# Norm statistics of the first twelve tiles reduced by GpSimd during the load, and the first product started channel chunk by channel chunk

## The edit

The statistics are reduced in two sets. `AHEAD` = 12: the first twelve tiles (144 of 192 columns, 48 of 64 groups) are worked out by GpSimd once VectorE has released them; TensorE's sums for them stand behind the weight transposes, ScalarE gives their mean, root and variance and adds up over their groups with `accum_out`, and VectorE takes one reciprocal for them after tile 13's statistics. After the last tile VectorE works on the other 48 columns (16 groups). The batch variance of the two sets is joined about a pivot, the mean over the first set: the sum of squares of all values less the pivot, less the square of the sum over 64. Then step 0 of the first tile is normalised, compared and multiplied chunk by chunk in the order 1, 2, 0. The numbers of matmuls without use go from (12, 4, 12, 10) to (12, 3, 8, 8).

```diff
+AHEAD = G - 4
-BUSY = (12, 4, 12, 10)
+BUSY = (12, 3, 8, 8)
+FIRST_CHUNKS = (1, 2, 0)
...
@@ ScalarE
+            act.wait_ge(ahead_sums, 1)
+            act.activation(gn_away[:, 0:AT], psum[:, GN_BANK - 2, 0:AT], ACT.Copy, scale=-1.0 / C).then_inc(ahead_away, 1)
+            act.wait_ge(ahead_sums, 2)
+            act.activation(gn_rstd[:, 0:AT], psum[:, GN_BANK - 1, 0:AT], ACT.Sqrt, scale=0.25 / C, bias=eps[:, 0:1]
+                           ).then_inc(ahead_root, 1)
+            act.activation(gn_var[:, 0:AT], psum[:, GN_BANK - 1, 0:AT], ACT.Identity, scale=0.25 / C, bias=eps[:, 0:1]
+                           ).then_inc(ahead_root, 1)
+            act.wait_ge(ahead_y, 1)
+            for k in range(KC):
...
+                act.activation(accum_out, by_chunk(mu[:, ahead])[:, :, k], ACT.Copy, accum_out=y_sum[:, k:k + 1]
+                               ).then_inc(ahead_y_sum, 1)
+            act.wait_ge(ahead_q, 1)
+            for k in range(KC):
...
+                act.activation(accum_out, by_chunk(tmp_a[:, ahead])[:, :, k], ACT.Copy,
+                               accum_out=ahead_squares[:, k:k + 1]).then_inc(ahead_q_sum, 1)
...
@@ VectorE, in the loop over tiles
+                        if g == AHEAD + 1:
+                            dve.wait_ge(ahead_root, 2)
+                            dve.reciprocal(gn_rstd[:, 0:AT], gn_rstd[:, 0:AT]).then_inc(ahead_inverse, 1)
@@ VectorE, behind the loop: mu_b, m2_b, a_b, b_b hold 48 columns, where mu, m2, tmp_a, tmp_b held 192
+            link(dve.tensor_tensor(mu_b, st[:, 1, :], st[:, 4, :], ALU.add))
             dve.sem_inc(gn_sums, 1)
+            link(dve.tensor_tensor(a_b, st[:, 1, :], st[:, 4, :], ALU.subtract))
+            link(dve.tensor_tensor(a_b, a_b, a_b, ALU.mult))
+            link(dve.tensor_tensor(m2_b, st[:, 2, :], st[:, 5, :], ALU.add))
+            link(dve.scalar_tensor_tensor(out=m2_b, in0=a_b, scalar=PN / 4.0, in1=m2_b, op0=ALU.mult, op1=ALU.add))
             dve.wait_ge(gn_sums, 2)
...
+            newton_rsqrt(rstd_b, var_b, tmp_b_groups, 1)
...
-            link(dve.tensor_tensor(by_chunk(mu), by_chunk(mu), over_chunks(gn_rstd), ALU.mult))
-            link(dve.tensor_reduce(bn_sum, mu.rearrange("p (s k) -> p k s", k=KC), AX.X, ALU.add))
-            link(dve.tensor_tensor(gn_tmp, gn_rstd, gn_rstd, ALU.mult))
-            link(dve.scalar_tensor_tensor(out=by_chunk(tmp_a), in0=over_slots(bn_sum), scalar=-1.0 / (G * T),
-                                          in1=by_chunk(mu), op0=ALU.mult, op1=ALU.add))
-            link(dve.tensor_tensor(by_chunk(tmp_b), by_chunk(m2), over_chunks(gn_tmp), ALU.mult))
-            link(dve.tensor_tensor(tmp_a, tmp_a, tmp_a, ALU.mult))
-            link(dve.scalar_tensor_tensor(out=tmp_a, in0=tmp_b, scalar=4.0 / PN, in1=tmp_a, op0=ALU.mult, op1=ALU.add))
-            link(dve.tensor_reduce(bn_square, tmp_a.rearrange("p (s k) -> p k s", k=KC), AX.X, ALU.add))
+            dve.wait_ge(ahead_q_sum, KC)
+            link(dve.tensor_tensor(by_chunk(mu_b), by_chunk(mu_b), over_chunks(rstd_b, rest), ALU.mult))
+            link(dve.tensor_tensor(tmp_b_groups, rstd_b, rstd_b, ALU.mult))
+            link(dve.tensor_tensor(by_chunk(mu_b), by_chunk(mu_b), over_slots(pivot_away, rest), ALU.add))
+            link(dve.tensor_tensor(by_chunk(b_b), by_chunk(m2_b), over_chunks(tmp_b_groups, rest), ALU.mult))
+            link(dve.tensor_reduce(past_pivot, mu_b.rearrange("p (s k) -> p k s", k=KC), AX.X, ALU.add))
+            link(dve.tensor_tensor(a_b, mu_b, mu_b, ALU.mult))
+            link(dve.scalar_tensor_tensor(out=a_b, in0=b_b, scalar=4.0 / PN, in1=a_b, op0=ALU.mult, op1=ALU.add))
+            link(dve.tensor_reduce(bn_square, a_b.rearrange("p (s k) -> p k s", k=KC), AX.X, ALU.add))
+            link(dve.tensor_tensor(bn_tmp, past_pivot, past_pivot, ALU.mult))
+            link(dve.tensor_tensor(bn_square, bn_square, ahead_squares, ALU.add))
+            link(dve.scalar_tensor_tensor(out=bn_square, in0=bn_tmp, scalar=-1.0 / GROUPS, in1=bn_square,
                                           op0=ALU.mult, op1=ALU.add))
             dve.sem_inc(bn_sums, 1)
...
+            link(dve.scalar_tensor_tensor(out=bn_sum, in0=pivot_away, scalar=-float(GROUPS), in1=past_pivot,
+                                          op0=ALU.mult, op1=ALU.add))
...
@@ VectorE, step 0 of the first tile
-            for k in range(1, KC):
-                dve.wait_ge(x_loaded[r][0], 16 * (G // XRING))
-                dve.tensor_scalar(x_ring[:, r, 0, :, k, :], x_ring[:, r, 0, :, k, :], affine1[:, g, k:k + 1],
-                                  affine1[:, g, T * KC + k:T * KC + k + 1], ALU.mult, ALU.add).then_inc(y_dve, 1)
-            dve.wait_ge(y_dve, KC - 1)
+            for k in FIRST_CHUNKS:
+                if k > 0:
+                    dve.wait_ge(x_loaded[r][0], 16 * (G // XRING))
+                    dve.tensor_scalar(x_ring[:, r, 0, :, k, :], x_ring[:, r, 0, :, k, :], affine1[:, g, k:k + 1],
+                                      affine1[:, g, T * KC + k:T * KC + k + 1], ALU.mult, ALU.add).then_inc(y_dve, 1)
+                    dve.wait_ge(y_dve, k)
+                else:
+                    dve.wait_ge(y_act, 1)
+                dve.tensor_scalar(spikes1[:, 0, k, 0:PN].rearrange("p (b n) -> p b n", b=PAIR), x_ring[:, r, 0, :, k, :],
+                                  1.0, None, ALU.is_ge, saturate=False).then_inc(first_chunks, 1)
...
@@ GpSimd, behind its part of the first weights; mu_a, m2_a, a_a, b_a hold 144 columns, rstd_a, var_a, tmp_groups 48
+            pool.wait_ge(x_free, AHEAD)
...
+            link(pool.tensor_tensor(mu_a, st[:, 1, :], st[:, 4, :], ALU.add))
+            pool.sem_inc(ahead_means, 1)
+            link(pool.tensor_tensor(b_a, st[:, 1, :], st[:, 4, :], ALU.subtract))
+            link(pool.tensor_tensor(b_a, b_a, b_a, ALU.mult))
+            link(pool.tensor_scalar(b_a, b_a, PN / 4.0, None, ALU.mult))
+            link(pool.tensor_tensor(m2_a, st[:, 2, :], st[:, 5, :], ALU.add))
+            link(pool.tensor_tensor(m2_a, m2_a, b_a, ALU.add))
+            link(pool.tensor_scalar(b_a, m2_a, 4.0 / PN, None, ALU.mult))
+            pool.wait_ge(ahead_away, 1)
+            link(pool.tensor_tensor(by_chunk(mu_a), by_chunk(mu_a), over_chunks(away_a, AT), ALU.add))
+            link(pool.tensor_tensor(a_a, mu_a, mu_a, ALU.mult))
+            link(pool.tensor_tensor(a_a, a_a, b_a, ALU.add))
+            pool.sem_inc(ahead_spread, 1)
+            pool.wait_ge(ahead_inverse, 1)
+            link(pool.tensor_tensor(tmp_groups, rstd_a, rstd_a, ALU.mult))
+            link(pool.tensor_tensor(tmp_groups, tmp_groups, var_a, ALU.mult))
+            link(pool.tensor_scalar(tmp_groups, tmp_groups, -0.5, 1.5, ALU.mult, ALU.add))
+            link(pool.tensor_tensor(rstd_a, rstd_a, tmp_groups, ALU.mult))
+            link(pool.tensor_tensor(by_chunk(mu_a), by_chunk(mu_a), over_chunks(rstd_a, AT), ALU.mult))
+            pool.sem_inc(ahead_y, 1)
+            link(pool.tensor_tensor(tmp_groups, rstd_a, rstd_a, ALU.mult))
+            link(pool.tensor_tensor(by_chunk(b_a), by_chunk(b_a), over_chunks(tmp_groups, AT), ALU.mult))
+            pool.wait_ge(ahead_y_sum, KC)
+            link(pool.tensor_scalar(pivot_away, y_sum, -1.0 / AT, None, ALU.mult))
+            link(pool.tensor_tensor(by_chunk(mu_a), by_chunk(mu_a), over_slots(pivot_away, AT), ALU.add))
+            link(pool.tensor_tensor(a_a, mu_a, mu_a, ALU.mult))
+            link(pool.tensor_tensor(a_a, a_a, b_a, ALU.add))
+            pool.sem_inc(ahead_q, 1)
...
@@ TensorE
+            pe.wait_ge(ahead_means, 1)
+            sum_up(GN_BANK - 2, mu[:, ahead], AT).then_inc(ahead_sums, 1)
+            pe.wait_ge(ahead_spread, 1)
+            sum_up(GN_BANK - 1, tmp_a[:, ahead], AT).then_inc(ahead_sums, 1)
...
-            for i in range(PIECES):
+            for c, k in enumerate(FIRST_CHUNKS):
+                pe.wait_ge(first_chunks, c + 1)
+                for m in range(FIRST):
+                    for w in (w1_hi, w1_lo):
+                        ins = pe.matmul(halves[:, 0, m, :], w[:, k, m * P:(m + 1) * P], spikes1[:, 0, k, 0:PN],
+                                        start=(c == 0 and w is w1_hi), stop=(c == KC - 1 and w is w1_lo))
+                    if c == KC - 1:
+                        ins.then_inc(first_done, 1)
+            for i in range(FIRST, PIECES):
```

More of the change, by code:

```diff
@@ L165, in spiking_mlp @@
         NS = G * T * KC
+        GROUPS = G * T
+        AT = AHEAD * T
+        ahead, behind = slice(0, AT * KC), slice(AT * KC, NS)
         stats = spikes2_mem[:, 0:6 * NS]
         mu, m2, tmp_a, tmp_b = (spikes2_mem[:, (6 + i) * NS:(7 + i) * NS] for i in range(4))
-        gn_mean, gn_var, gn_rstd, gn_tmp, gn_shift = (
+        gn_away, gn_var, gn_rstd, gn_tmp, gn_shift = (
             spikes2_mem[:, 10 * NS + i * G * T:10 * NS + (i + 1) * G * T] for i in range(5))
@@ L199, in spiking_mlp @@
         gn_sums = sem("gn_sums")
+        pool_step = sem("pool_step")
```

(125 more changed lines are left out.)

## What the kernel has to compute

```python
def _gn(v, G=16, eps=1e-5):          # v[T, B, C, N]: 16 groups over B's axis, 2 samples each
    g = v.reshape(T, G, B // G, C, N)
    m, s = mean(g, (2, 3, 4)), var(g, (2, 3, 4))
    return ((g - m) / sqrt(s + eps)).reshape(v.shape)

def layer(x):
    h = batchnorm(x, fc2_gamma, fc2_beta)   # one mean and one variance for each channel, over T, B, N
    h = lif(h)                              # v += (h - v) / 1.5; s = v >= 1; v *= 1 - s, over T
    h = einsum('tbcn,hc->tbhn', h, fc1_w) + fc1_b     # H = 1536
    h = batchnorm(h, fc1_gamma, fc1_beta)
    h = lif(h)
    return einsum('tbhn,ch->tbcn', h, fc2_w) + fc2_b

out = x + layer(_gn(x))
```

## The kernel as it stood

| | before |
|---|---|
| median of 3 runs | 1654.95 us (1654.57 to 1655.38) |
| profiled execution | 1653.68 us |
| its span | 1651.9 us |
| TensorE busy | 94% of the span |
| VectorE busy | 83% of the span |
| ScalarE busy | 51% of the span |
| GpSimd busy | 9% of the span |
| TensorE's share of the chain that ended last | 92% |
| mean granted TensorE clock | 0.985 of full speed |

### Its profile

The page is one execution under the profiler, slowest core; times in us unless marked ns, Lnnn a source line. Parts: engine busy times, 40 slices in busy tenths (PEclk is TensorE's granted clock), DMA queues, the critical chain, the costliest instruction groups (busy, mean ns, idle before and its releaser), DMA issues.

```text
span 1651.9 us, 19216 instructions
## 1 busy us (share of the span) xinstructions
PE 1545.2 (94%) x7358; PEld 722.9 (44%) x7358; DVE 1371.4 (83%) x1905; ACT 837.9 (51%) x769; POOL 142.0 (9%) x94
## 2 busy tenths in 40 slices
PE   0139999999999999999999999999999999999999
PEld 0115444444444444444445544444444444444455
DVE  7998867667777777897998999989999989899951
ACT  2307565665555555563545654454555544554530
POOL 0200000000000000000000110111222210122210
PEclk9769999999999999999999999999999999999999
DMA  9966877788666666457997699999999999999984
GB/s 366 395 230 234 296 280 266 275 284 282 241 239 244 260 268 255 205 205 249 330 327 250 218 341 338 330 283 274 315 300 294 331 343 332 296 291 298 286 237 79
DMA packets 173836, 461.16 MB, mean 279 GB/s; under 512 B 53552, under 2 KB 67120, under 8 KB 173744
## 3 DMA queue, kind: packets, MB, share of 16 engines
q1 hardware_dynamic: 143776, 422.12, 67.8%
q0 software_dynamic: 20128, 35.44, 12.7%
q10 hardware_dynamic: 9840, 2.36, 0.9%
HBM read 264.85 MB, written 192.68 MB: 277 GB/s over the span
## 4 chain that ended last, share of the span: by engine, by line
PE 92%; DMA 3%; DVE 2%; SPq 2%; issue 0%; ACT 0%; DVEq 0%
PE psum L1075 44%; PE psum L1097 40%; PE psum L1102 6%; DMA x_mem<-in_x 3%; SPq L295 1%; DVE spikes_mem L647 1%; PE psum L1042 1%; PE psum L1053 1%; PE psum L1113 1%; SPq L300 0%; PE psum L1024 0%; DVE x_mem L791 0%; DVE mem L799 0%; DVE mem L969 0%; DVE spikes_mem L671 0%
## 5 line engine op out<-in xcount | busy, mean ns | idle before, releaser
L1075 PE MATMUL psum<-mem 128*128 128x512 fp8e4 (+1 forms) x3432 | 733.5, 376 | 0.0
L1075 PEld LDWEIGHTS psum<-mem 128*128 128x128 f16 x3432 | 335.4, 98 | 395.5 <-ACT mem L489 0.9
L778 DVE BATCH_NORM_STATS2 mem<-mem 128x6 f32<-128x512 f32 x540 | 337.6, 681 | 148.5 <-ACT mem L489 148.0
L489 ACT ACTIVATE mem<-psum 128x1536 f32<-128x1536 f32 (+1 forms) x188 | 272.7, 1451 | 319.4 <-PE psum L1075 317.0
L502 ACT ACTIVATE x_mem<-x_mem,affine 128x1568 f32<-128x1568 f32 x192 | 310.3, 1686 | 87.1 <-DMA x_mem<-h_spill 81.3
L867 DVE SCALAR_TENSOR_TENSOR lif_state<-x_mem 128x784 f32<-128x784 f32 x288 | 269.7, 969 | 50.3 <-ACT x_mem L502 49.6
L870 DVE SCALAR_TENSOR_TENSOR x_mem<-lif_state,x_mem 128x784 f32<-128x784 f32 x288 | 267.9, 969 | 0.6
L1097 PE MATMUL psum<-mem,w_lo 128*128 128x512 fp8e4 x756 | 204.3, 379 | 0.0
L1097 PE MATMUL psum<-spikes_mem,w_hi 128*128 128x512 fp8e4 x756 | 204.3, 379 | 0.0
L1097 PE MATMUL psum<-spikes_mem,w_lo 128*128 128x512 fp8e4 x756 | 204.3, 379 | 0.0
L1097 PE MATMUL psum<-mem,w_hi 128*128 128x512 fp8e4 x756 | 204.3, 379 | 0.0
(11 more groups left out here) (123 smaller groups left out, 699.7 us busy)
## 6 DMA issues: line engine op xcount, KB each, us to landing
x_mem<-h_spill SPq DMA_DIRECT2D x96, 1568.0 KB, 12.2
h_spill<-mem SPq DMA_DIRECT2D x180, 768.0 KB, 3.9
x_mem<-in_x SPq DMA_DIRECT2D x111, 588.0 KB, 11.3
mem<-in_x POOLq DMA_DIRECT2D x46, 588.0 KB, 11.4
out<-mem SPq DMA_DIRECT2D x46, 588.0 KB, 6.2
h_spill<-mem SPq DMA_DIRECT2D x12, 784.0 KB, 7.4
mem<-in_x POOLq DMA_DIRECT2D x14, 294.0 KB, 6.9
out<-mem SPq DMA_DIRECT2D x14, 294.0 KB, 4.7
```

The source lines that it names most:

```text
L489: act.activation(there, here, ACT.Copy).then_inc(g1_read, 1)
L778: ins = dve.bn_stats(h_stats[:, m, T + (s - 1) * BLOCKS + i, :], stage[:, j % STAGES, i * BANK:(i + 1) * BANK])
L1075: ins = pe.matmul(here[:, i, :], w[:, k, m * P:(m + 1) * P], spikes1[:, s % SPIKE_RING, k, i * size:(i + 1) * size], start=(n == 0), stop= ...
```

## A guess before measuring

TensorE was taken to set the pace from 124.25 us, with VectorE's small-operation chain delaying it; 2.4 us net from the shorter chain and 0.3 us from the chunked start made 2.7 us: 1652.2 us, 1650.7 to 1653.5 us in 8 of 10 cases.

## On the chip

About level: a run takes 0.13% less time than it did.

| | before | after |
|---|---|---|
| median | 1654.82 us (22 runs, 1654.01 to 1655.38) | 1652.67 us (22 runs, 1652.05 to 1653.34) |
| ratio | | 0.9987, 95% interval 0.9981 to 0.9993 |
| profiled execution, its span | 1653.68 us, 1651.9 us | 1653.07 us, 1651.3 us |
| mean granted TensorE clock of it | 0.985 | 0.982 |

The changed kernel is 2.15 us faster. The two profiled executions differ by only 0.6 us. Two accidents of those executions hide most of the rest: the load ended 0.6 us later in the profile of after, and TensorE's clock stood at half speed there in a stretch where it was full in the profile of before. So the two traces are compared by distances inside the stage, and the clock is looked at by itself.

A forecast was written before the change was run, and what follows sets the result against it.

The forecast's parts named there:

- The main cause is the one that was named: Start-up: VectorE's chain of small operations, 110.41 to 124.25 us, delays TensorE; delay removed there is removed from the end.
- The reduction ahead shortens the chain by 2.4 us net.: Behind the last statistics: VectorE operations on 48 columns instead of 192, less 0.8 us for joining the sets; net 2.4 us.
- The chunked start brings the first matmul 0.9 us earlier and VectorE gives 0.6 us of it back at step 1.: First product, steps 0 and 1: first matmul about 0.9 us sooner, most given back by VectorE's later step 1 comparison.
- The forecast left 0.3 us as gain: First product's start: about 0.3 us of the chunked start's gain left after step 1's later comparison.
- GpSimd keeps up.: Last 25 us of loading: GpSimd's about twenty 144-column operations, some 10 us, are hidden.
- the slow way that was named: GpSimd operations over 1.2 us each; VectorE waits at the reciprocal and merge; 5 us lost, 1657.5 us; no separate chance.
- Nothing behind 124.25 us gives the gain back.: From the first product to the end: TensorE hardly waits, so nothing later gives back delay removed ahead of 124.25 us.

The follow-up runs named there:

- the second timing: The changed kernel unchanged, timed once more against the kernel before, on another chip than the one-part kernels: 1652.43 us against 1654.67 us, 0.9987.

## Afterwards

### Why the prediction was nearly right

The kernel took 1652.67 us where 1652.2 us was forecast, 2.15 us less than before instead of 2.7 us, and inside the stated range of 1650.7 to 1653.5 us. The main cause is the one that was named: VectorE's chain of small operations between the last statistics and the first real matmul works on 48 columns instead of 192. The reduction ahead, put in alone, took 1652.87 us against 1654.67 us, 1.8 us less in the medians (interval of the ratio 0.9983 to 1.0001, four of its 11 runs at 1654.1 to 1654.5 us); its trace shows the shorter chain outright, below. The chunked start alone made no difference that can be measured (1654.62 against 1654.67 us).

- *The reduction ahead shortens the chain by 2.4 us net.* Right. Traces must be compared at the same TensorE clock. With half speed in the second sum, the chain with its first comparison took 14.48 us before (110.85 to 125.33 us) and 11.99 us with the reduction ahead alone (110.93 to 122.92 us): 2.5 us.
- *The chunked start brings the first matmul 0.9 us earlier and VectorE gives 0.6 us of it back at step 1.* Right in both. With the chunked start the first matmul came 0.8 us earlier (11.99 us behind the first small operation without it, 11.19 us with it, both at half speed), and then TensorE waited 0.44 us for the comparison of step 1 and its first 96 matmuls took 16.7 instead of 16.1 us. The forecast left 0.3 us as gain; the traces leave 0.2 us.
- *GpSimd keeps up.* Right. Its 144-column operations took 0.42 to 0.63 us, far from the 1.2 us that would have hurt, and it ended 7.6 us before the last statistics were in (103.4 and 111.0 us). So the slow way that was named, with VectorE held up twice, did not come; its price was added up wrongly too, as 1652.2 and 5 us make 1657.2 and not 1657.5 us. The Trainium skill (GPSIMD Engine Reference, section 3.1) measures an f32 add of 2048 columns on GpSimd at 1.96 times the VectorE time. At the small width that both engines worked on here the trace has a smaller ratio: 48 columns took 0.26 to 0.28 us on GpSimd and 0.21 us on VectorE, 1.3 times.
- *Nothing behind 124.25 us gives the gain back.* This step failed. It read the chain of waits, all TensorE from the first real matmul (124.25 us) on, as if TensorE alone set the pace there, and put the loss at nothing. ScalarE was nearly late as well: at 384 us it empties TensorE's result out of PSUM (an eviction) behind two transposing DMAs that it issues, and TensorE had hardly any slack there before. In the trace of before the eviction ahead of the DMAs began at 378.33 us and the one behind them at 384.36 us; after the change at 377.09 and 383.97 us. The first moved 1.24 us forward, the second 0.39 us, since the last DMA held ScalarE for 4.66 instead of 3.82 us, and TensorE waited 0.63 us (1.24 less 0.39 less 0.63: the slack before was some 0.2 us). With the two DMAs put into separate jobs the changed kernel took 1651.95 us, 2.7 us under before and 0.5 us under the changed kernel on the same chip (1652.43 us), though single runs of the two overlap (1651.3 to 1652.3 and 1651.8 to 1653.4 us). The traces say the same: the 2928 matmuls behind the first 96 took 622.57 us before, 623.56 and 623.10 us in the two traces of the changed kernel, and 622.54 us with the DMAs apart. The same edit moved the kernel before by 0.1 us. So about 0.5 us of the gain is lost behind the start, which is what the forecast lacked.

The sum for the changed kernel at full clock, with the distances of its second trace: from VectorE's first small operation to the first real matmul 13.84 us before and 10.62 us now, so 3.2 us gained, less 0.6 us in the first 96 matmuls, less 0.5 us in the 2928 behind them (the wait for ScalarE is 0.4 us of it), 2.1 us; measured 2.15 us, and 2.24 us in the second timing. In the first trace of the changed kernel the last term was 1.0 us: 0.63 us at 385 us, and 0.35 us at 147 us, where TensorE's weight load waited for an eviction that had waited for a store to DRAM. So a second place just behind the start costs something in some executions; with the old numbers of matmuls without use put back TensorE waited 0.54 us there, and with the chunked start alone the weight load waited 0.22 us at 149 us, so this place does not need the reduction ahead.

What stays open: why the last DMA's issue grew from 3.8 us to 4.66, 4.48, 4.75 and 4.40 us in the four profiles that have the reduction ahead and the two DMAs together, when the two pairs of DMAs before it did not change (3.75 to 3.93 us); whether their earlier start, by 1.3 to 2.2 us, has to do with it; and why 4 of 11 runs of the reduction ahead alone and 5 of 11 with the old numbers of matmuls without use were some 1.4 us longer, which none of the changed kernel's 33 runs was. No trace caught such a run, and the second timing of the changed kernel was on another chip than those two, so the chip is not ruled out.

### What to carry to other kernels

Where one engine runs without a gap behind a start-up stage, a microsecond off that stage is a microsecond off the end only as long as every other engine keeps its distance; look at the places where the release comes just in time, because there a small delay of another engine becomes a wait (here 0.8 us more of one DMA issue against 0.2 us of slack), and slack does not show in a list of waits. In a chain of short dependent operations, cut the columns and count the operations apart: the fixed part of each stays. Splitting the first piece of work to start sooner pays only until the second piece is late, since the same producer has to make both.

### What the runs showed of the hardware

TensorE's granted clock rose to full speed (2.4 GHz) behind the first matmuls without use, and in six of the eight profiles it fell back to half (1.2 GHz) for 3 to 7 us between 111 and 121 us. In the profile of after it fell at about 113.3 us, and TensorE had been at work since 111.37 us but for 0.4 us ahead of the second sum. The stretches of before and of after show it (us, TensorE busy, granted clock, DMA share, GB/s). Before:

```profile
115.00:121.00 6.00, 3.58 (x18) 1.00 0.00 0
```

After, with the clock near half (more of the stretch is busy there, in part because each matmul takes longer at half speed):

```profile
115.00:121.00 6.00, 5.49 (x16) 0.57 0.01 3
```

What it costs is one sum of six small matmuls: 1.46 instead of 0.84 to 0.89 us with 16 columns, 1.54 instead of 0.90 us with 64. The same kernel does either: in 9 of 54 timed runs of the kernel before the mean granted clock was 0.985, and these took 1653.9 to 1654.3 us, where all runs together had a median of 1654.67 us with most of them at 0.982. The profile of before was such a run, that of after was not, which is one reason why these two profiles differ by only 0.6 us. The Trainium skill (TensorE: Matmul & The Clock Gate, Part 1) says that how many matmuls run slow varies from run to run of one kernel; the two traces of the changed kernel agree, with half speed from 113.3 to 120.1 us in one and from 113.7 to 117.1 us in the other.

An instruction of ScalarE that issues a transposing DMA held the engine 1.4 to 1.5 us when it stood first. When it followed another at once it held the engine 3.75 to 3.93 us, and at the last of the three places 4.40 to 4.75 us in the profiles with the reduction ahead. With jobs between the two, the second took 1.46 us in the median of three and 2.2 to 2.4 us at most.
